# Sixteen transfers of a position bias, issued in the attention block and not in the setup block

**Profile.** One profiled execution on the slowest core, in us unless ns is written; L12 is line 12 of the kernel. 1 busy time (PEld: TensorE's weight loads), 2 busy tenths in 40 slices (PEclk: granted clock), 3 DMA queues, 4 the chain that ended last, 5 costly groups with the idle time before them and its releaser, 6 DMA issues. The chain is left out here.

```text
span 4190.0 us, 180857 instructions
## 1 busy us (share of the span) xinstructions
PE 3964.6 (95%) x76838; PEld 2751.8 (66%) x76838; DVE 3011.2 (72%) x13940; ACT 1788.8 (43%) x6149; POOL 172.4 (4%) x402
## 2 busy tenths in 40 slices
PE   3999669999999999999999999999999999998999
PEld 3777556666666666666666666666666666665665
DVE  2677667777777777777777777777777777777555
ACT  1111244444444444444444444444444444453222
POOL 1121000000000000000000000000000000000000
PEclk9887879999999999999999999999999999999999
DMA  2011310000000000000000000000000000000000
GB/s 68 18 35 35 104 64 3 3 3 3 3 3 3 3 3 3 4 3 3 3 3 3 3 3 3 3 3 3 3 4 3 3 3 3 3 20 18 10 10 13
DMA packets 46773, 51.58 MB, mean 12 GB/s; under 512 B 11957, under 2 KB 39861, under 8 KB 46005
## 3 DMA queue, kind: packets, MB, share of 16 engines
q1 hardware_dynamic: 46004, 40.48, 3.1%
HBM read 36.28 MB, written 4.19 MB: 10 GB/s over the span
## 5 line engine op out<-in xcount | busy, mean ns | idle before, releaser
L913 PE MATMUL psum<-room,h_parts 128*32 128x384 f16 x65536 | 2826.0, 326 | 47.2 <-DVE h_parts L1038 46.2
L913 PEld LDWEIGHTS psum<-room,h_parts 128*32 128x32 f16 x65536 | 1870.4, 97 | 916.1 <-DVE h_parts L1038 267.5
L1000 DVE STREAM_TRANSPOSE turned<-psum 128x128 f32<-128x128 f32 x1024 | 311.4, 304 | 583.2 <-PE psum L913 583.2
L1096 ACT ACTIVATE r_by<-gates 128x32 f32<-128x32 f32 x1024 | 253.6, 248 | 873.2 <-DVE gates L979 873.2
L1026 DVE TENSOR_TENSOR_SCAN state<-w_by,h_terms 128x128 f32<-128x128 f32 x1024 | 434.8, 425 | 140.3 <-ACT h_terms L1102 1.7
L1105 ACT ACTIVATE h_parts<-state 128x32 f16<-128x32 f32 x1024 | 284.4, 278 | 502.9 <-DVE state L1026 502.9
L752 DVE CUSTOM_DVE_ANT_0 products<-routes 128x128 f32<-128x128 f32 x1855 | 478.1, 270 | 4.3 <-ACT routes L745 3.3
L1018 DVE TENSOR_TENSOR_SCAN pre_n<-r_by,n_terms 128x96 f32<-128x96 f32 x1024 | 366.3, 358 | 23.5 <-ACT r_by L1096 2.6
L979 DVE TENSOR_TENSOR gates<-turned 128x32 f32<-128x32 f32 x2048 | 360.3, 176 | 0.0
L1010 DVE STREAM_TRANSPOSE n_terms<-psum 128x128 f32<-128x128 f32 x1024 | 331.0, 323 | 0.0
L1102 ACT ACTIVATE h_terms<-pre_n 128x32 f32<-128x32 f32 x1024 | 269.2, 263 | 120.3 <-DVE pre_n L1018 3.3
(11 more groups left out here) (166 smaller groups left out, 2976.1 us busy)
## 6 DMA issues: line engine op xcount, KB each, us to landing
xs_room<-in_L_ffn_gru_w_hh_dram SPq DMA_DIRECT2D x16, 1536.0 KB, 6.7
room<-in_L_attn_x_dram SPq DMA_DIRECT2D x8, 256.0 KB, 5.4
x_scratch<-room SPq DMA_DIRECT2D x8, 256.0 KB, 2.3
room<-x_scratch SPq DMA_DIRECT2D x32, 64.0 KB, 2.3
out_dram<-room SPq DMA_DIRECT2D x32, 64.0 KB, 2.0
xs_room<-in_L_ffn_gru_w_ih_dram SPq DMA_DIRECT2D x3, 512.0 KB, 5.7
xs_room<-in_L_ffn_gate_w_dram SPq DMA_DIRECT2D x7, 128.0 KB, 2.5
xs_room<-in_L_ffn_up_w_dram SPq DMA_DIRECT2D x7, 128.0 KB, 2.5
```

The source lines that it names most:

```text
L913: last = nc.tensor.matmul(psum[32 * j:32 * j + 32, bank_of(k, half), 0:3 * P], h_parts[:, q, c, :], w_hh_s[:, s, half, 4 * c + j, :, :].re ...
L1000: nc.vector.transpose(turned[:, half, 0, :], gate_bank(k, half, 0)).then_inc(r_turned[half], 1)
```

**Old kernel.**

| what | us |
|---|---|
| median of 3 runs | 4158.72 |
| lowest and highest run | 4143.32 and 4177.86 |
| span of the profiled execution | 4190.0 |
| TensorE busy, of that span | 3964.6 (95%) |
| VectorE busy | 3011.2 (72%) |
| ScalarE busy | 1788.8 (43%) |
| first VectorE instruction of the attention block | starts at 50.82 |

**Computes.**

```python
def _L0_attn_ref(x, qkv_w, qkv_b, rpb, proj_w, proj_b):
    B, L, C = x.shape                       # 8, 512, 128; HEADS = 16, K = 13, NS = 6
    qkv = (x @ qkv_w.T + qkv_b).reshape(B, L, 3, HEADS, HEAD_DIM).transpose(2, 0, 3, 1, 4)
    q, k, v = (qkv[0] * SCALE, qkv[1], qkv[2])
    i = jnp.arange(L)
    ni = jnp.clip(i - NS, 0, L - K)
    pi = NS + jnp.where(i < NS, NS - i, 0) + jnp.where(i + NS >= L, L - i - 1 - NS, 0)
    nbr, bidx = ni[:, None] + jnp.arange(K), pi[:, None] + jnp.arange(K)
    attn = jnp.einsum('bhld,bhlkd->bhlk', q, k[:, :, nbr, :]) + rpb[:, bidx][None]
    attn = jax.nn.softmax(attn, axis=-1)
    out = jnp.einsum('bhlk,bhlkd->bhld', attn, v[:, :, nbr, :])
    return out.transpose(0, 2, 1, 3).reshape(B, L, C) @ proj_w.T + proj_b

x = x + _layernorm(_L0_attn_ref(_layernorm(x), ...))
x = x + _layernorm(_L0_ffn_ref(_layernorm(x), ...))   # recurrence of 512 steps, then the experts
```

**Patch.** The sixteen `dma_start` calls leave the end of SyncE's setup program and stand, unaltered and in the same order, at the start of its attention program, ahead of the three loads of the input weights of the recurrence and the first load of its state weights. No wait is added or removed.

```diff
@@ setup block, SyncE @@
                 sp.dma_start(ctx_bias[:, :], ctx_b.rearrange("(c p) -> p c", p=P),
                              allow_slow_non_contiguous=True).then_inc(in_ready, 16)
-                for t in range(TPS):
-                    lo, hi = (NS if t == 0 else 0), (P - NS if t == TPS - 1 else P)
-                    sp.dma_start(bias_win[lo:hi, t, :, :],
-                                 bass.AP(tensor=rpb.tensor, offset=NS, ap=[[0, hi - lo], [2 * K - 1, HEADS], [1, K]])
-                                 ).then_inc(bias_in, 16)
-                for n in range(NS):
-                    for row, t, col in ((n, 0, 2 * NS - n), (P - NS + n, TPS - 1, NS - 1 - n)):
-                        sp.dma_start(bias_win[row:row + 1, t, :, :], rpb[:, col:col + K].unsqueeze(0)).then_inc(bias_in, 16)
                 sp.wait_ge(in_ready, 16 * (3 + B))
@@ attention block, SyncE @@
+                for t in range(TPS):
+                    lo, hi = (NS if t == 0 else 0), (P - NS if t == TPS - 1 else P)
+                    sp.dma_start(bias_win[lo:hi, t, :, :], ...).then_inc(bias_in, 16)
+                for n in range(NS):
+                    for row, t, col in ((n, 0, 2 * NS - n), (P - NS + n, TPS - 1, NS - 1 - n)):
+                        sp.dma_start(bias_win[row:row + 1, t, :, :], ...).then_inc(bias_in, 16)
                 for g in range(3):
                     sp.dma_start(raw[1][:, g * G:(g + 1) * G].rearrange("p (m k) -> p m k", k=C),
                                  ih_rows[:, g * GM:(g + 1) * GM, :]).then_inc(max_in[1], 16)
                 load_hh(sp, 0, 0).then_inc(max_in[0], 16)
```

More of the change, by code:

```diff
@@ L303, in _ @@
             def _(sp):
+                for t in range(TPS):
+                    lo, hi = (NS if t == 0 else 0), (P - NS if t == TPS - 1 else P)
+                    sp.dma_start(bias_win[lo:hi, t, :, :],
+                                 bass.AP(tensor=rpb.tensor, offset=NS, ap=[[0, hi - lo], [2 * K - 1, HEADS], [1, K]])
+                                 ).then_inc(bias_in, 16)
+                for n in range(NS):
+                    for row, t, col in ((n, 0, 2 * NS - n), (P - NS + n, TPS - 1, NS - 1 - n)):
+                        sp.dma_start(bias_win[row:row + 1, t, :, :], rpb[:, col:col + K].unsqueeze(0)).then_inc(bias_in, 16)
                 for g in range(3):
```

**Effect.** New time over old: 0.9955, so close to no change.

| | before | changed |
|---|---|---|
| median of 22 runs each, us | 4164.26 | 4148.8 |
| lowest and highest, us | 4143.32 and 4189.71 | 4119.39 and 4168.31 |
| span of the profiled execution, us | 4190.0 | 4161.2 |

The ratio of the times is 0.9955, with a 95% interval of 0.9935 to 0.9975. That is 18.7 us of 4164.26, between 10 and 27 us: faster, by less than 1%. The ratio is not that of the two medians, which lie 15.5 us apart. The two profiled executions differ by 28.8 us.

The account below looks back on a forecast made before the run. The prediction took SyncE's issuing to bound the end of the setup block, and TensorE to be the busy engine from attention on. 4158.7 - 25.9 = 4132.8 us; it predicted 4133 us, range 4108 to 4160.

Parts of the forecast that it names:

- The start: End of setup block: ends near 24.9 us without SyncE's bias issuing, so the attention chain starts 25.9 us earlier.
- The transfers in their new place: Attention block: 29.7 us of issuing beside it, 5.7 us left before first bias use; no wait or a few microseconds.
- Nothing gives it back: From attention to the end: TensorE is the busy engine, so the whole 25.9 us earlier start lasts.
- the sizing of TensorE's half-speed clock: Attention block: one more or fewer 20 us half-speed stretch, TensorE fully busy, is worth about 10 us, spreading the time.
- the base: Whole kernel before the change: 4158.7 us, from which the forecast subtracted 25.9 us.
- The way to a slower end: Attention block: without TensorE's idle gap ahead, its clock falls earlier and longer; four more stretches cost 40 us, giving 4173 us.

**Why the prediction was right on the start and missed the median by 16 us.**

**The main cause.** The kernel is faster because all engines waited at the end of the setup block for SyncE to issue sixteen bias transfers that nothing there needs. With the issuing moved, attention starts at 24.39 us and not at 50.82 us, 26.43 us earlier, and the first use of the bias is 26.44 us earlier too. That it is issuing and not landing was shown with four of the transfers left in the setup block: attention then started at 34.79 us, half a microsecond behind the fourth issue, while bias traffic ran on to about 44 us.

**The start.** A start 25.9 us earlier was forecast, from the end of the other engines' work at 24.15 us. It came out at 26.43 us.

**The transfers in their new place.** The forecast was 29.7 us of issuing, to 54.6 us, some 5.7 us ahead of the first use, and no wait. Measured: 29.0 us, to 53.38 us, 6.4 us ahead of the first use at 59.75 us, where VectorE waits 14.17 us for TensorE as it did before. The recurrence weights were to be issued 4 us later at no cost: it was 2.6 us for the first, and SyncE still waits 88.8 us behind them. With the transfers left out altogether, the first scores stood 35.37 us behind the start as against 35.36 us with them.

**Nothing gives it back.** The forecast that the gain lasts to the end holds in the profiles that have three long spells at half speed each. The span from the start of attention to its last store was 435.42 us before and 436.39 us after, and 435.78 us with the transfers left out.

**What missed.** 4133 us was forecast and 4148.8 us measured. The step that missed is the sizing of TensorE's half-speed clock, and with it the base. The prediction took a stretch of 20 us at half speed as the unit, worth about 10 us, and added its sum up from 4158.7 us, the median of three runs. The unit is larger: a spell lasts about 38 us and costs 13.7 to 15.8 us, from profiles of one, two and three spells.

The times fall into steps of that size. In the first comparison the 22 runs before lie near 4147, 4161, 4176 and 4190 us, and the 22 after near 4121, 4136, 4149 and 4166 us: each step is 24 to 27 us lower, as the start is. The six profiled runs fit: three spells on the highest step of their kernel, two on the third and one on the second. The mean granted clock of the other runs agrees. Of the 22 runs after, 17 read 0.985, 0.981, about 0.977 and 0.973 on the four steps, and 38 us at half speed out of 4150 us is 0.0046 of the mean; the other five read 0.006 to 0.009 lower on the same steps, which stays unexplained.

Only 7 runs after, as against 12 before, fell on the lower two steps, so the median fell by 15.5 us, and the base rose from 4158.7 to 4164.3 us with more runs. 5.5 us of base and 10.4 us of missing difference (25.9 - 15.5) are the miss.

**Was that lasting?** Most likely not. The changed kernel, compared once more over 6 runs, was 40 us faster by the ratio (0.9904, interval 0.987 to 0.9938), this time with 5 of its 6 runs at or below the second step, as against 11 of 29 before. The start's 26.4 us, a ratio of 0.9937, lies just inside both intervals. Over both comparisons 23 of 51 runs before and 12 of 28 after fell on the lower two steps, 45% and 43%, so the first comparison had bad luck and the second good luck. Their means are 4168.0 us and 4143.9 us, 24.1 us apart, with about 7 us of uncertainty either way. That fits the start's 26.4 us, and it does not exclude 18.7 us, so a lasting loss by more spells per run is neither shown nor ruled out.

**The way to a slower end** was that the clock falls earlier and longer once TensorE's idle gap of 36 us ahead of attention is gone. Counted from the start of attention, its first long spell began after 62 us before and after 104 us with the change, and each profile has three. With 130 transposes put into that gap of the kernel before, the ratio was 0.9985 (0.9959 to 1.0011), no loss; but 21 us of the gap were left, and TensorE was at half speed again when attention began, as without them. What decides how many spells a run has stays open: the changed kernel had three in one profile and two in another.

**What to carry to other kernels.**

An engine that only issues transfers can still hold everyone at a block's end: compare the last issue in its stream with the last landing that the block waits for, and move what is issued in between to where it is first needed, if the issue time fits ahead of that use. The Trainium skill, "DMA: Bandwidth & Descriptors", section "Rules for kernel authors", advises to issue a transfer early and to wait for it late; the trace here agrees with the late wait (none at the first use, 6.4 us after the last issue), while the early issue, ahead of a meeting of all engines, cost 26.4 us. Where run times come in steps, compare profiles with equal numbers of half-speed spells, or steps with steps, before a difference of less than one step is explained.

**What the runs showed of the hardware.**

- TensorE ran the first sequence's matmuls at half speed in all six profiles. In the kernel before, two matmuls of one line and shape took 1.91 us at 99.78 us and 1.02 us at 107.23 us. The clock column reads 1.00 in both places, as it is no reading ahead of the first change of level in a trace. With the 130 transposes in setup, TensorE rose to full speed under them (11 in the 2 us from 18 us, 20 in the next 2 us) and fell to 0.50 at about 37 us, idle since 33.4 us.
- TensorE's clock fell under full load too. In the kernel before it fell to 0.50 at about 113 us, when TensorE had been busy for 43.65 of the last 58 us. With the same instructions on TensorE the first long spell began 62 us after the start of attention in the kernel before, 104 us after it with the change, 63 us without the transfers, and 191 us after it, at about 226 us, with four transfers left in setup, whose windows are these:

```profile
100.00:224.00 124.00, 114.88 (x740) 88.53 (x740) 98.73 (x246) 26.09 (x37) 22.12 (x27) 1.00 0.09 30
224.00:262.00 38.00, 38.00 (x153) 31.96 (x153) 17.17 (x47) 1.88 (x3) 4.81 (x6) 0.53 0.02 7
```

- The Trainium skill, "TensorE: Matmul & The Clock Gate", section "What's actually happening", says that the default state is throttled and that activity releases the throttle. The opening agrees: half speed at first, full speed under the 130 transposes, half speed again in the idleness behind them. The long spells go the other way, as the window with 38.00 of 38.00 us busy at 0.53 shows.
- A spell costs less than the clock alone would have it. Half of 38 us would be 19 us; 13.7 to 15.8 us were measured.
